# Fenwick attention with a routed feed-forward layer: order of the second softmax, the second shift and the last projections

## The diff under test

In ScalarE's list the exponential of half 1 moves ahead of the copy of the last values. In VectorE's list `second_shift_scale` moves ahead of the first softmax, `softmax_front(1)` stands directly behind `softmax_back(0)`, one product of half 0 lies between the two pieces of the second softmax, and the other seven products follow it. In TensorE's list `shift_probs(1)` comes after two distances of `attend(0)` and not after five, and `project(2)` goes ahead of `h2_transposes(0)`. No operation is added, removed or altered.

```diff
             exponentials(0)
             scores_out(1)
             values_out(0, 0)
+            exponentials(1)
             values_out(0, 1)
-            exponentials(1)
             attention_out(0)
...
             hT_rest(0)
             qk_products(0, 2, NV)
             qk_products(1, 0, NV)
+            second_shift_scale()
             softmax_front(0)
             softmax_back(0)
+            softmax_front(1)
             pv_products(0, PV_V[:1])
-            second_shift_scale()
-            softmax_front(1)
-            pv_products(0, PV_V[1:4])
             softmax_back(1)
-            pv_products(0, PV_V[4:])
+            pv_products(0, PV_V[1:])
             pv_products(1, PV_V)
...
             values(0, 1)
-            attend(0, PV_ORDER[0][:5])
+            attend(0, PV_ORDER[0][:2])
             shift_probs(1)
-            attend(0, PV_ORDER[0][5:])
+            attend(0, PV_ORDER[0][2:])
             attend(1, PV_ORDER[1][:3])
...
             project(1)
+            project(2)
             h2_transposes(0)
-            project(2)
             down(0)
```

## The program it belongs to

```python
mod = silu(c) @ wmod                       # sa, ca, ga, sb, cb, gb: shift, scale, gate, twice
h = layernorm(x) * (1 + ca) + sa
q, k, v = heads(h @ W_qkv + b_qkv)
attn = softmax(where(fenwick_mask, q @ k.T * 16**-0.5, -inf))
x = x + ga * ((attn @ v) @ W_proj + b_proj)
h = layernorm(x) * (1 + cb) + sb
gate = softmax(h @ router_W.T + router_b)  # 6 experts, the best 2 kept and renormalised
x = x + gb * (h @ base_W.T + base_b + shared_lora(h) + sum_e w_e * routed_lora_e(h))
```

## The kernel as it stood

| what | value |
|---|---|
| time, median of 3 executions | 80.19 us (80.18 to 80.4) |
| the profiled execution | 80.52 us; span of its slowest core (4) 78.5 us |
| spans of the cores | 74.9 to 78.5 us, granted clock 0.974 to 0.915 |
| busy on core 4: TensorE, VectorE, GpSimd, ScalarE | 90%, 67%, 55%, 43% |
| chain of work that ended last | TensorE 61%, VectorE 18%, DMA 8% |
| granted clock in 50 to 52, 52 to 54, 54 to 57, 57 to 60 us | core 4: 1.00, 0.76, 0.59, 1.00; core 1: 1.00 in all |
| the 30 attend matmuls (line 989) behind the second shift | core 4: 4.74 us; core 1: 3.47 us |

### One profiled run, no edit

One profiled execution on the slowest core, in us unless ns is written; L12 is line 12 of the kernel. 1 busy time (PEld: TensorE's weight loads), 2 busy tenths in 40 slices (PEclk: granted clock), 3 DMA queues, 4 the chain that ended last, 5 costly groups with the idle time before them and its releaser, 6 DMA issues.

```text
span 78.5 us, 1354 instructions; the slowest of 8 cores (74.9 to 78.5 us)
## 1 busy us (share of the span) xinstructions
PE 70.3 (90%) x476; PEld 56.1 (71%) x476; DVE 52.6 (67%) x153; ACT 33.5 (43%) x63; POOL 42.8 (55%) x60
## 2 busy tenths in 40 slices
PE   3994595999999999999999999769999999989950
PEld 1330584877897798558785999669988997869730
DVE  1062510995834976999666999999991735888840
ACT  0614187858799999320732323100040036182100
POOL 2004406099649979988089699869990130610000
PEclk9999995556999888889999999995699999999999
DMA  0889999995251000000000000000000000000033
GB/s 9 182 138 291 300 316 301 310 310 195 74 123 25 20 0 0 0 4 0 0 8 0 0 0 0 4 8 0 0 0 0 0 0 0 0 0 8 0 134 134
DMA packets 5273, 5.68 MB, mean 72 GB/s; under 512 B 1161, under 2 KB 4370, under 8 KB 5266
## 3 DMA queue, kind: packets, MB, share of 16 engines
q1 hardware_dynamic: 4306, 4.54, 19.3%
q10 hardware_dynamic: 960, 1.05, 5.5%
HBM read 5.06 MB, written 0.52 MB: 71 GB/s over the span
## 4 chain that ended last, share of the span: by engine, by line
PE 61%; DVE 18%; DMA 8%; ACT 4%; issue 2%; POOL 2%; POOLq 1%; SPq 0%; DVEq 0%; ACTq 0%
PE pA L889 14%; DMA xs<-in_x 8%; PE pQ L989 8%; PE pQ L889 5%; PE pS L928 4%; PE pS L951 4%; PE pA L1001 4%; DVE prod L683 3%; PE pA L989 3%; PE pS L967 3%; PE pA L928 3%; PE pA L874 2%; PE pQ L1032 2%; DVE ssum L663 2%; DVE smax L653 2%
## 5 line engine op out<-in xcount | busy, mean ns | idle before, releaser
L308 POOL TENSOR_TENSOR vareps<-mv,lnc 128x2 f32<-128x2 f32 (+2 forms) x7 | 1.4, 206 | 16.3 <-DVE mv L579 16.3
L370 POOL TENSOR_TENSOR prod<-probs,vals 128x512 f32<-128x512 f32 x8 | 8.8, 1121 | 1.6 <-DVE probs L669 1.6
L683 DVE TENSOR_TENSOR prod<-pS,vals 128x512 f32<-128x512 f32 x15 | 9.2, 681 | 0.1
L989 PE MATMUL pQ<-circ_sb,prod 128*128 128x128 f32 x66 | 9.2, 300 | 0.0
L576 DVE BATCH_NORM_STATS2 bn<-xs 128x6 f32<-128x256 f32 x12 | 4.3, 413 | 7.2 <-DMA xs<-in_x 7.2
L989 PEld LDWEIGHTS pQ<-circ_sb,prod 128*128 128x128 f32 x66 | 8.8, 160 | 0.1
L641 DVE TENSOR_TENSOR prod<-pQ,keys_own 128x512 f32<-128x512 f32 x14 | 8.5, 679 | 0.0
L353 POOL TENSOR_TENSOR prod<-queriesT,keys_back 128x512 f32<-128x512 f32 (+1 forms) x6 | 7.0, 1194 | 0.4 <-ACT keys_back L423 0.4
L496 ACT ACTIVATE attnT<-pQ,bqkv_sb 128x256 f32<-128x256 f32 (+1 forms) x4 | 1.5, 416 | 12.9 <-PE pQ L989 12.9
L353 POOL TENSOR_TENSOR prod<-queriesT,keys_own 128x512 f32<-128x512 f32 (+1 forms) x5 | 5.8, 1179 | 1.7 <-ACT queriesT L423 1.7
L825 PE MATMUL pS<-warm_sb 128*128 128x512 bf16 x16 | 5.6, 529 | 1.2 <-DVE warm_sb L771 1.2
(11 more groups left out here) (142 smaller groups left out, 171.9 us busy)
## 6 DMA issues: line engine op xcount, KB each, us to landing
xs<-in_x SPq DMA_DIRECT2D x2, 512.0 KB, 11.9
wmodT_sb<-in_wmodT SPq DMA_DIRECT2D x1, 1024.0 KB, 14.8
xs<-in_x SPq DMA_DIRECT2D x2, 256.0 KB, 5.1
wmod_sb<-in_wmod ACTq DMA_DIRECT2D x1, 512.0 KB, 7.4
wqkv_sb<-in_wqkv ACTq DMA_DIRECT2D x2, 256.0 KB, 9.9
wqkv_sb<-in_wqkv SPq DMA_DIRECT2D x1, 256.0 KB, 11.6
wproj_sb<-in_wproj SPq DMA_DIRECT2D x1, 256.0 KB
wbase_sb<-in_wbase SPq DMA_DIRECT2D x1, 256.0 KB
```

The costliest lines, as they stand in the source:

```text
L370: g_.tensor_tensor(prod[h][k][:, :].rearrange("p (a d) -> p a d", d=DH), probs[h][:, k, :].unsqueeze(2).broadcast_to([P, PH, DH]), values_ ...
L683: v.tensor_tensor(prod[h][k][:, :].rearrange("p (a d) -> p a d", d=DH), pr.unsqueeze(2).broadcast_to([P, PH, DH]), values_at(h, k), ALU.mult)\
L989: ins = t_.matmul(pW[i][:, (m * n + t) * P:(m * n + t + 1) * P], prod[h][k][:, at:at + P], place, start=(k == PV_ORDER[h][0] and t == 0 an ...
```

## Expected

TensorE was taken as the limit between the second half's scores and the output tail, idling once, 1.05 us, before the second shift. 0.65 gained, 0.65 lost, 0.3 from the clock on the slowest core: 79.9 us, range 79.0 to 80.8.

## Timing with the edit

Change in run time: +3.7%.

The changed kernel takes 82.79 us (82.74 to 83.11, four executions) against 80.3 us (80.18 to 80.86) for the kernel before. The ratio is 1.037, 95% interval 1.032 to 1.042; like the ratios further down it leaves out executions in which the cores of a die ran disturbed at a lower clock, while the medians hold all executions, so it is not quite the ratio of the medians. The forecast was 79.9 us, in a range of 79.0 to 80.8.

A forecast was written before the change was run, and what follows sets the result against it.

The forecast's parts named there:

- The second softmax's probabilities: VectorE begins the second softmax when its scores are transposed, near 45.4; probabilities ready at 49.6, 2.0 us earlier.
- TensorE's wait ahead of the shift: TensorE does two attends, reaches the second shift at about 49.2 and waits 0.4 us where it waited 1.05.
- The price that the prediction put on the new order: At the second shift, with two attends ahead of it, the 2.0 us shrink to 0.65 on the path.
- the 1.3 us of a lowered clock: On cores whose clock sinks after TensorE's idle time, shorter idling may save a further 1.3 us; 0.3 for the slowest core.
- The early second projection: In the tail, 0.86 us of matmuls ahead of ScalarE's h2T copies make later work about 0.65 us later.
- The copy of the second shift and scale: Moved into VectorE's idle 1.28 us ahead of the first softmax, the 1.02 us copy costs nothing.
- The prediction's strongest way to a slower kernel: Copy and second softmax's small operations beside GpSimd's products take up to 0.6 us more each; wait stays, 80.8 us.

## Looking back

### Why the prediction was wrong

The main cause of the slower kernel is TensorE's clock. TensorE waits 1.41 us ahead of the second shift of probabilities, and behind that wait the granted clock sinks to 1.2 GHz on all eight cores, where it sank on two of eight before. With the wait filled by six matmuls whose results nobody reads, and nothing else changed, the stage from the first softmax to the first projection fell from 19.35 to 17.69 us on seven cores, and from 20.98 to 17.68 us on the eighth. That is 1.66 us of the 2.86 that a core which kept its clock before now loses. The rest is 0.72 us of reordering that did not pay (17.69 against 16.97) and 0.48 us in the tail. The 0.72 us come from contention with GpSimd: one of its products delayed the last operation of the softmax, and with it the shift, by 0.85 us. With that product held back and the clock kept, the stage took 16.85 us.

The kernel as a whole lost 2.5 us and not 2.86, because in its profile the slowest core of before had already paid for a lowered clock. Between the two profiles the span of the slowest core grew by 2.3 us: another core is the slowest in the changed kernel, which entered the stage 1.1 us later (41.01 against 39.92 us), took 0.7 us more in it (19.34 against 18.64) and 0.48 us more in the tail.

Point by point:

- The second softmax's probabilities were to come 2.0 us earlier. This step failed, and the rest fell with it. The second shift started 0.58 us earlier (11.10 against 11.68 us after the first softmax began). The 2.0 us were added up from durations measured in other surroundings. In the new place three operations of VectorE began while a GpSimd instruction still had a good part of its time to run, and took 0.40, 0.26 and 0.84 us longer. The largest, the last operation of the softmax, went from 0.56 to 1.40 us. With the one GpSimd product beside it held back, it took 0.56 us again and the shift started 0.85 us earlier; for the other two the cause is read from the traces and was not tried. The Trainium skill says in GPSIMD Engine Reference, Specifications, that the two engines share their SBUF interfaces and that VectorE instructions with two SBUF inputs are among those which contend. The traces agree: the stretched maximum, the first product and the last softmax operation all read two SBUF tensors, while the operations that read PSUM kept their 0.62 us.
- TensorE's wait ahead of the shift was to shrink from 1.05 to 0.4 us. It grew to 1.41. The price that the prediction put on the new order, 2.0 - 0.65 = 1.35 us for 12 matmuls moved behind the shift, was nearly right: they cost 1.28 us, from the kernel with TensorE's order changed alone, less the 1.66 us of its lowered clock. So the shift had to come at least 1.28 us earlier to pay. With the GpSimd product held back it came 1.43 us earlier, and where the clock stayed up the stage took 16.85 us against 16.97, a gain of 0.12 and not 0.65.
- A shorter wait was to save some of the 1.3 us of a lowered clock. That the clock sinks behind this wait was seen; the sign was wrong, because the wait did not shrink. Its size was 1.66 us, as the shift slows down too. Nor is a shorter wait enough: at 0.58 us three of eight cores still lost their clock, and at 1.05 us two of eight. Only the filled waits kept all eight up, in the profiled executions of three kernels. The Trainium skill puts it, in TensorE: Matmul & The Clock Gate, What's actually happening, as "the default state is throttled, and activity releases the throttle"; these runs agree in that unread work was enough.
- The early second projection was to cost the tail about 0.65 us. Right in kind and a little large: 0.48 us (18.09 against 17.61 on every core). It went when that line alone was put back.
- The copy of the second shift and scale, moved ahead of the first softmax, was to cost nothing. Right: 0.16 us, in idle time. In its old place it took 1.02 us and ended as the GpSimd product beside it did, at 46.3 us.
- The prediction's strongest way to a slower kernel was contention with GpSimd, priced at 80.8 us. It was the right way, but the price let the stage come out even and had nothing in it for the clock. The stage lost 0.72 us even with its clock kept, and the longer wait took the clock of every core, 1.66 us. Adding 1.66 to 80.8 gives 82.5, near the 82.79 measured, but partly by luck: the 0.72 us are missing in that sum, while it charges the full 1.66 us to a kernel whose slowest core had in part paid it before, and 0.17 us too much to the tail.

What stays open: why some cores keep their clock with the same wait. One of eight did at 1.42 us, and the runs do not tell what differs. The length of the wait alone does not order the kernels either: 0.58 us with 8 attend matmuls ahead of it was followed by a lowered clock on three cores, and 1.05 us with 20 ahead of it on two, in one profiled execution each. Whether the narrow matmuls of the shift help to lower the clock was not tried by itself; they do not do so alone.

### What to carry to other kernels

When an operation is moved, take its duration from a row where the same neighbours run, and look how far the neighbour's instruction has got when the operation begins. VectorE operations with two SBUF inputs that began during a GpSimd instruction were up to 0.84 us longer here; the same maximum that took 0.81 us there had taken 0.41 beside a GpSimd product that was nearly done. Work that an engine does while it waits for something is not free to move: the matmuls ahead of the wait hid it and kept TensorE active, and behind it they cost 1.28 us plus a clock that cost 1.66. Read the granted clock of all cores in the stage, and where a short wait of TensorE can't be removed, fill it.

### What the runs showed of the hardware

A wait of TensorE of as little as 0.58 us ahead of the narrow matmuls was followed by a stretch at 1.2 GHz on three of eight cores, 1.05 us on two, 1.41 us on all eight in one kernel (about twice as long on one of them) and seven in another, 2.3 us on all eight, and about twice as long on four of those. One such stretch cost 1.62 to 1.69 us in every kernel that had it. VectorE's 128x2 copy from SBUF to SBUF took 1.02 us beside GpSimd and 0.16 without it. A VectorE operation with two SBUF inputs that began during a GpSimd product ended only after it: the 128x32 maximum about 0.05 us after it, the 128x384 operation 0.42. It goes the other way too: the GpSimd product that began 0.05 us behind VectorE's first product of before took 1.56 us, and the next one 1.05.
